# Attention heads: output and sums in one PSUM bank, a third bank for the scores, the multiply on GpSimd one head later

## The diff under test

The raw output and the sums of a head share bank 7, and the scores of the exponentials get banks 4, 5 and 6. The maxima are turned into the first maxima bank, and the products that write that bank wait for the split. ScalarE copies the sums to SBUF in pair 3, VectorE inverts them there, and GpSimd multiplies at the start of the head after, ahead of its additions. The sums over keys of tiles 12 to 15 all move to pair 1 of the next head. In the last head VectorE adds tiles up to 13 (before, up to 11), and all its sums over keys come after the values.

```diff
+    LAST_PE_TILES = [14, 15]
+    LAST_ADDS = range(2, LAST_PE_TILES[0])
-    TURN_PAIR, SUM_PAIR = 5, 2
+    TURN_PAIR, TILE_SUM_PAIR, SUM_PAIR, COPY_PAIR = 5, 1, 2, 3
+    E_BANKS = 3
+    FREED_BY_SPLIT = 2 * TURN_PAIR - (NT - AHEAD) + 2
...
-    p_a, p_b = banks[:, 0:4, :].rearrange("p (b c) q -> p b c q", b=2), banks[:, 4:6, :]
-    p_o, p_d = banks[:, 6, :], banks[:, 7, 0:QC]
-    p_inv = banks[:, 7, QC:2 * QC]
+    p_a, p_b = banks[:, 0:4, :].rearrange("p (b c) q -> p b c q", b=2), banks[:, 4:4 + E_BANKS, :]
+    p_o, p_d = banks[:, 7, 0:QC], banks[:, 7, QC:2 * QC]
+    p_turned = p_a[0:NQ, 0, 0, 0:P]
...
         def invert_piece(h, n):
             cols = slice(n * PIECE, (n + 1) * PIECE)
-            dve.wait_ge(den_done, h + 1)
-            dve.reciprocal(p_inv[:, cols], p_d[:, cols]).then_inc(inverted, 1)
-
-        def normalise(h):
-            dve.wait_ge(o_raw_done, h + 1)
-            wait(dve, o_stored, 16 * N_STORES * h)
-            dve.wait_ge(inverted, PIECES * (h + 1))
-            dve.tensor_tensor(o_out[:], o_raw[:, h % 2], p_inv, ALU.mult).then_inc(o_norm, 1)
+            wait(dve, o_norm, h)
+            dve.wait_ge(den_copied, h + 1)
+            dve.reciprocal(rden[:, cols], den[:, cols]).then_inc(inverted, 1)
...
+                    if kt == 2 * COPY_PAIR and c == 0 and h > 0:
+                        wait(act, inverted, PIECES * (h - 1))
+                        act.wait_ge(den_done, h)
+                        act.activation(den[:], p_d, ACT.Copy).then_inc(den_copied, 1)
...
-                    act.activation(ex[:, kt % RING, c * 512:(c + 1) * 512], p_b[:, c, :], ACT.Exp,
+                    act.activation(ex[:, kt % RING, c * 512:(c + 1) * 512], p_b[:, half % E_BANKS, :], ACT.Exp,
                                    scale=SCALE).then_inc(exp_done, 1)
...
+        def normalise(h):
+            pool.wait_ge(o_raw_done, h + 1)
+            wait(pool, o_stored, 16 * N_STORES * h)
+            pool.wait_ge(inverted, PIECES * (h + 1))
+            pool.tensor_tensor(o_out[:], o_raw[:, h % 2], rden[:], ALU.mult).then_inc(o_norm, 1)
+
         for h in range(H - 1):
+            if h > 1:
+                normalise(h - 2)
             for n, (k, odd) in enumerate(POOL_ADDS):
...
+            if r == FREED_BY_SPLIT:
+                pe.wait_ge(m_split, 2 * h)
...
         def turn_minus_max(h):
-            wait(pe, o_norm, h - 1)
+            if h > 0 and h + 1 < H:
+                pe.wait_ge(a_used, SLOTS * h + FREED_BY_SPLIT - 1)
             wait(pe, nm_done, h)
-            pe.transpose(p_d[0:NQ, 0:P], nm[:, h % 2, :], id_f[:]).then_inc(turned, 1)
+            pe.transpose(p_turned, nm[:, h % 2, :], id_f[:]).then_inc(turned, 1)
...
-            wait(pe, exp_done, 2 * (NT * h + kt) + c - 1)
-            pe.matmul(p_b[:, c, :], ka[h % U][0:ROWS + 2, kt * P:(kt + 1) * P],
+            half = 2 * (NT * h + kt) + c
+            wait(pe, exp_done, half - E_BANKS + 1)
+            pe.matmul(p_b[:, half % E_BANKS, :], ka[h % U][0:ROWS + 2, kt * P:(kt + 1) * P],
...
+        def sum_tiles(h):
+
+            for kt in PE_TILES:
+                sum_over_keys(ex[:, kt % RING, :]).then_inc(tile_summed, 1)
...
+        def sums_of_last_head():
+
+            h = H - 1
+            pe.wait_ge(added_dve, len(LAST_ADDS))
+            sum_over_keys(acc[:, h % 2, 0], start=True)
+            sum_over_keys(acc[:, h % 2, 1])
+            for kt in LAST_PE_TILES:
+                mm = sum_over_keys(ex[:, kt % RING, :], stop=(kt == LAST_PE_TILES[-1]))
+            mm.then_inc(den_done, 1)
...
+                if j == COPY_PAIR:
+                    wait(pe, den_copied, h)
                 if PAIRS * h + j > 0:
                     values_of_pair(PAIRS * h + j - 1)
                 if j == TURN_PAIR and h + 1 < H:
                     turn_minus_max(h + 1)
+                if j == TILE_SUM_PAIR and h > 0:
+                    sum_tiles(h - 1)
                 if j == SUM_PAIR and h > 0:
                     sums_added_up(h - 1)
         values_of_pair(PAIRS * H - 1)
-        sums_added_up(H - 1)
+        sums_of_last_head()
```

More of the change, by code:

```diff
@@ L665, in attention @@
     o_raw = T("o_raw", [P, 2, QC], F32)
-    rden_last = T("one_over_sum_of_last_head", [P, QC], F32)
+    den = T("sum", [P, QC], F32)
+    rden = T("one_over_sum", [P, QC], F32)
     o_out = T("o_out", [P, QC], F32)
-    p_a, p_b = banks[:, 0:4, :].rearrange("p (b c) q -> p b c q", b=2), banks[:, 4:6, :]
-    p_o, p_d = banks[:, 6, :], banks[:, 7, 0:QC]
-    p_inv = banks[:, 7, QC:2 * QC]
+    p_a, p_b = banks[:, 0:4, :].rearrange("p (b c) q -> p b c q", b=2), banks[:, 4:4 + E_BANKS, :]
+    p_o, p_d = banks[:, 7, 0:QC], banks[:, 7, QC:2 * QC]
+    p_turned = p_a[0:NQ, 0, 0, 0:P]
     wo_hi_done, wo_split = S("wo_hi_done"), S("wo_split")
@@ L679, in attention @@
     b_done, exp_done, pv_done = S("exp_scores_done"), S("exp_done"), S("tile_done")
+    tile_summed = S("tile_summed")
     added, added_dve = S("pool_added"), S("dve_added")
-    den_done, inverted = S("sum_done"), S("sum_piece_inverted")
+    den_done, den_copied, inverted = S("sum_done"), S("sum_copied"), S("sum_piece_inverted")
     o_raw_done, o_norm, o_stored = S("o_raw_done"), S("o_normalised"), S("o_stored")
@@ L744, in _ @@
                 load_rows(sp, d, h + U - 1, qa[u], ka[u], qk_loaded[u])
-            if h > 0:
-                store(h - 1)
+            if h > 1:
+                store(h - 2)
             if h + 1 < H:
                 load_max_rows(h + 1)
+        store(H - 2)
         sp.wait_ge(o_stored, 16 * N_STORES * (H - 1))
@@ L766, in split_minus_max @@
             dve.wait_ge(turned, h + 1)
-            dve.tensor_copy(m_hi[:], p_d[0:NQ, 0:P]).then_inc(m_split, 1)
+            dve.tensor_copy(m_hi[:], p_turned).then_inc(m_split, 1)
             dve.wait_ge(m_split, 2 * h + 1)
-            dve.tensor_tensor(m_lo[:], p_d[0:NQ, 0:P], m_hi[:], ALU.subtract).then_inc(m_split, 1)
+            dve.tensor_tensor(m_lo[:], p_turned, m_hi[:], ALU.subtract).then_inc(m_split, 1)
         def add_tile(k):
-            tiles, dst = EVEN if k in EVEN else ODD, acc[:, (H - 1) % 2, k % 2]
-            fresh = k == tiles[1]
-            if k == EVEN[1]:
+            dst = acc[:, (H - 1) % 2, k % 2]
+            fresh = k < 4
+            if k == LAST_ADDS[0]:
                 dve.wait_ge(den_done, H - 2)
             if not fresh:
-                dve.wait_ge(added_dve, adds_until(k) - 2)
+                dve.wait_ge(added_dve, k - 3)
             dve.wait_ge(exp_done, 2 * (NT * (H - 1) + k + 1))
-            first = ex[:, tiles[0] % RING, :] if fresh else dst
+            first = ex[:, (k - 2) % RING, :] if fresh else dst
             dve.tensor_tensor(dst, first, ex[:, k % RING, :], ALU.add).then_inc(added_dve, 1)
@@ L812, in _ @@
                     minus_max(h + 1)
-                if j == INVERT_PAIRS[-1] and h > 0:
-                    normalise(h - 1)
                 if h == H - 1:
                     for kt in (2 * j, 2 * j + 1):
-                        if kt in EVEN[1:] + ODD[1:]:
+                        if kt in LAST_ADDS:
                             add_tile(kt)
@@ L823, in _ @@
         dve.tensor_tensor(last_block(o_lo, 0), last_block(oT, 0), last_block(o_hi, 0), ALU.subtract).then_inc(last_lo_done, 1)
+        dve.wait_ge(o_norm, H - 1)
         dve.wait_ge(den_done, H)
-        dve.reciprocal(rden_last[:], p_d).then_inc(inverted, 1)
+        dve.reciprocal(rden[:], p_d).then_inc(inverted, 1)
         dve.wait_ge(pv_done, NT * H)
@@ L828, in _ @@
         dve.wait_ge(inverted, PIECES * (H - 1) + 1)
-        dve.tensor_tensor(o_out[:], p_o[:, 0:QC], rden_last[:], ALU.mult).then_inc(o_norm, 1)
+        dve.tensor_tensor(o_out[:], p_o, rden[:], ALU.mult).then_inc(o_norm, 1)
         dve.wait_ge(last_hi_done, 1)
@@ L846, in _ @@
                         act.wait_ge(pv_done, NT * h)
-                        act.activation(o_raw[:, (h - 1) % 2], p_o[:, 0:QC], ACT.Copy).then_inc(o_raw_done, 1)
+                        act.activation(o_raw[:, (h - 1) % 2], p_o, ACT.Copy).then_inc(o_raw_done, 1)
+                    if kt == 2 * COPY_PAIR and c == 0 and h > 0:
+                        wait(act, inverted, PIECES * (h - 1))
+                        act.wait_ge(den_done, h)
+                        act.activation(den[:], p_d, ACT.Copy).then_inc(den_copied, 1)
                     old = NT * h + kt - RING
@@ L850, in _ @@
                         act.wait_ge(pv_done, old + 1)
-                        if old % NT in EVEN + ODD and old // NT == H - 1:
+                        if old // NT == H - 1:
                             act.wait_ge(added_dve, adds_until(old % NT))
-                        elif old % NT in EVEN + ODD:
+                        elif old % NT in PE_TILES:
+                            act.wait_ge(tile_summed, len(PE_TILES) * (old // NT) + PE_TILES.index(old % NT) + 1)
+                        else:
```

(34 more changed lines are left out.)

## The program it belongs to

```python
def _L0_attn_ref(x, Wq, bq, Wk, bk, Wv, bv, Wo, bo):
    B, L, E, H = (2, 1024, 512, 16)
    HD = E // H
...
    scale = 1.0 / np.sqrt(HD)
    scores = jnp.einsum('bhsd,bhed->bhse', q, k) * scale
    attn = jax.nn.softmax(scores, axis=-1)
    out = jnp.einsum('bhse,bhed->bhsd', attn, v)
    out = out.transpose(0, 2, 1, 3).reshape(b, l, e)
    return out @ Wo.T + bo
...
x = L0_attn_x          # 4 x 2048 x 512
x = x + 0.5 * _L0_ffn_ref(_layernorm(x, axis=-1), L0_ffn_weight_q, L0_ffn_weight_scale, L0_ffn_bias)
x = x + _L0_attn_ref(_layernorm(x, axis=-1), L0_attn_Wq, L0_attn_bq, L0_attn_Wk, L0_attn_bk, L0_attn_Wv, L0_attn_bv, L0_attn_Wo, L0_attn_bo)
x = x + 0.5 * _L0_ffn_ref(_layernorm(x, axis=-1), L0_ffn_weight_q, L0_ffn_weight_scale, L0_ffn_bias)
```

## Baseline

| What | Value |
|---|---|
| Median of 3 runs | 721.07 us (719.11 to 766.44) |
| The profiled execution's own time | 719.37 us |
| Span of its slowest core | 717.5 us |
| TensorE busy (matmuls) | 656.5 us, 91% |
| VectorE / ScalarE / GpSimd busy | 519.8 / 372.6 / 512.8 us |
| From one head's copy of the raw output (405.82 us) to the next (434.25 us) | 28.43 us |
| First scores of a pair without sums (405.62 us) to those of the next (408.85 us) | 3.23 us |
| The same for a pair with sums (401.53 to 405.62 us) | 4.09 us |

### Its profile

One profiled execution on the slowest core, in us unless ns is written; L12 is line 12 of the kernel. 1 busy time (PEld: TensorE's weight loads), 2 busy tenths in 40 slices (PEclk: granted clock), 3 DMA queues, 4 the chain that ended last, 5 costly groups with the idle time before them and its releaser, 6 DMA issues. The chain is left out here.

```text
span 717.5 us, 15434 instructions; the slowest of 8 cores (714.6 to 717.5 us)
## 1 busy us (share of the span) xinstructions
PE 656.5 (91%) x4703; PEld 396.7 (55%) x4712; DVE 519.8 (72%) x747; ACT 372.6 (52%) x692; POOL 512.8 (71%) x264
## 2 busy tenths in 40 slices
PE   0589999899799999999999999999999999899874
PEld 0157776678555555555555555555555555455641
DVE  3898779757767778678687776786786877545675
ACT  2653334211146666566666666665665667754333
POOL 1975778746688779779788797797797977910245
PEclk9999999999869999999999999999999999999875
DMA  8900324463560220202203302122033000000011
GB/s 237 307 18 0 119 91 160 174 193 125 140 162 2 67 62 22 69 24 61 68 10 69 73 9 68 37 47 68 10 72 70 10 1 11 9 1 9 0 45 74
DMA packets 23694, 50.09 MB, mean 70 GB/s; under 512 B 4064, under 2 KB 6880, under 8 KB 22176
## 3 DMA queue, kind: packets, MB, share of 16 engines
q1 hardware_dynamic: 23616, 49.11, 24.3%
HBM read 31.79 MB, written 14.68 MB: 65 GB/s over the span
## 5 line engine op out<-in xcount | busy, mean ns | idle before, releaser
L856 ACT ACTIVATE p_exponentials<-banks 128x512 f32<-128x512 f32 x512 | 278.2, 595 | 159.2 <-PE banks L905 158.7
L183 DVE TENSOR_REDUCE maxima<-banks 128x1 f32<-128x1024 f32 x240 | 283.1, 1211 | 105.6 <-PE banks L172 105.3
L882 POOL TENSOR_TENSOR p_exp_sums<-p_exp_sums,p_exponentials 128x1024 f32<-128x1024 f32 x120 | 282.0, 2403 | 0.4 <-ACT p_exponentials L856 0.4
L913 PE MATMUL banks<-p_exponentials,v 128*32 128x256 f32 x2048 | 143.5, 386 | 0.0
L882 POOL TENSOR_TENSOR p_exp_sums<-p_exponentials 128x1024 f32<-128x1024 f32 x30 | 70.9, 2382 | 72.4 <-ACT p_exponentials L856 72.4
L905 PE MATMUL banks<-p_q_rows,p_k_rows 98*128 98x512 f32 x256 | 96.9, 439 | 3.1 <-ACT p_exponentials L856 3.0
L905 PE MATMUL banks<-rows_of_head 98*128 98x512 f32 x256 | 98.2, 446 | 0.4 <-ACT p_exponentials L856 0.4
L913 PEld LDWEIGHTS banks<-p_exponentials,v 128*32 128x32 f32 x2048 | 53.7, 109 | 54.7 <-issue 32.7
L172 PE MATMUL banks<-p_k_rows,p_q_rows 96*128 96x512 f32 x256 | 71.0, 398 | 0.1
L905 PEld LDWEIGHTS banks<-p_q_rows,p_k_rows 98*128 98x128 f32 x256 | 43.0, 187 | 50.0 <-issue 46.0
L905 PEld LDWEIGHTS banks<-rows_of_head 98*128 98x128 f32 x256 | 44.2, 191 | 46.9 <-issue 42.0
(11 more groups left out here) (129 smaller groups left out, 802.0 us busy)
## 6 DMA issues: line engine op xcount, KB each, us to landing
p_k_rows<-scratch_k SPq DMA_DIRECT2D x24, 256.0 KB, 4.7
rows_of_head<-scratch_k SPq DMA_DIRECT2D x21, 256.0 KB, 4.6
scratch_k<-p_rotated_hi SPq DMA_DIRECT2D x8, 512.0 KB, 3.4
scratch_k<-p_rotated_then_lo SPq DMA_DIRECT2D x8, 512.0 KB, 3.4
p_cos_sin_cos<-in_rope SPq DMA_DIRECT2D x4, 768.0 KB, 9.5
rows_of_head<-scratch_q SPq DMA_DIRECT2D x24, 128.0 KB, 4.8
p_q_rows<-scratch_q SPq DMA_DIRECT2D x24, 128.0 KB, 4.8
x<-in_x SPq DMA_DIRECT2D x8, 256.0 KB, 12.1
```

The lines of the kernel that those rows point to most:

```text
L183: dve.tensor_reduce(mx[:, h % 2, r // 2, r % 2:r % 2 + 1], scores, AX.XY, ALU.max).then_inc(used, 1)
L856: act.activation(ex[:, kt % RING, c * 512:(c + 1) * 512], p_b[:, c, :], ACT.Exp, scale=SCALE).then_inc(exp_done, 1)
L882: pool.tensor_tensor(dst, first, ex[:, k % RING, :], ALU.add).then_inc(added, 1)
L913: mm = pe.matmul(p_o[c * HD:(c + 1) * HD, 0:QC], v_all[:, kt, h * HD:(h + 1) * HD], ex[:, kt % RING, c * QC:(c + 1) * QC], start=(kt == 0) ...
```

## Timing with the edit

The edit saved 1.2% of the run time.

The changed kernel takes 711.6 us (median of 4 runs, 711.0 to 712.2) against 720.8 us before: the ratio is 0.9884, with a 95% interval of 0.9865 to 0.9903. It is 8 to 9 us faster, beyond the noise, and by less than 2%. In some runs the cores of one die show a lower granted clock than the others and the kernel takes longer, so the ratio leaves the run of 766.44 us before out. The spans of the changed kernel's cores go from 706.5 to 710.7 us, of the kernel before from 714.6 to 717.5 us.

What follows compares the result with a forecast made beforehand. TensorE was taken to bound the attention heads. Thirteen heads give 11 us, heads 0 and 14 some 4 us, the last head costs about 1.5 us: 720.5 - 13.5 = 707 us, range 700 to 716 us.

Steps and rivals of the forecast that it cites:

- the largest term of the sum: Thirteen heads: pairs 7, 0, 1 and 2 keep 1.16 us, pairs 3 to 6 lose about 0.3; 0.85 us a head, 11 us.
- The main cause: Odd tile's second score matmul on TensorE: two banks make it need the second exponential's bank, three the one before.
- The size of the wait: Second load of the odd tile's scores, 0.30 us idle: about 0.29 us a pair goes, 2.3 us a head of eight pairs.
- The price of the turn: Pairs 3 to 6: TensorE's products must wait for VectorE's split of the maxima; they gain nothing and lose about 0.3 us.
- Heads 0 and 14: Heads with less VectorE work at the turn: some 4 us more gained.
- The last head: Two more VectorE additions and 0.86 us of sums at its tail: gains nothing, about 1.5 us back.
- GpSimd has room: GpSimd between additions ending at 430.94 us and the next head's at 435.88 us: a 128x256 multiply takes an estimated 0.6 us.

## Looking back

### Why the prediction was right, and where it missed

The forecast was 707 us, that is 13.5 us less than before. Measured were 711.6 us, some 9 us less: the direction holds and the time lies in the range of 700 to 716 us. But the largest term of the sum, 0.85 us for each of 13 heads, was more than twice the 0.35 us that a head became shorter.

**The main cause holds.** The kernel is faster because the third score bank takes away a wait of TensorE. The second product of the odd tile's scores needed the bank that the pair's second exponential was still reading. With three banks it needs an earlier one. With the changed kernel put back to two banks and nothing else altered, the profiled execution took 726.8 us where that of the changed kernel took 712.2 us, and a head 28.98 us instead of 28.10 us. The rest of the change, with two banks and the turned maxima in a bank of their own, took 719.6 us, nearly the time before (ratio 0.9961, interval 0.9928 to 0.9994).

**The size of the wait was the step that failed.** The prediction took the 0.30 us idle time of the weight load as 0.29 us of each pair, four pairs of which would keep it: 1.16 us. A pair gained 0.18 us (3.23 to 3.05 us), four pairs 0.70 us. The idle time belonged to the load queue. The matmul rows had what it cost: from the odd tile's scores to the values it took 0.72 us before and takes 0.56 us now. A gain of 0.29 us would have left 0.43 us there, less than the 0.56 us that two such products and the change to the values still take with no wait in front of them. At that place the work changes from weights of 128 columns to weights of 32 columns in four column groups, and the first such load still starts 0.36 us after the load before it is done. The Trainium skill, "TensorEngine Tiling (Array Packing)", Key Properties, says that a change of tiling mode drains TensorE; the 0.36 us agrees with that, though no run here separates the drain from the streaming of the last product.

**The price of the turn was right in size.** It was forecast that pairs 3 to 6 gain nothing and lose 0.3 us, since the turned maxima lie in a maxima bank and the next products wait until VectorE has split them into a high and a low part. They lost 0.33 us (12.92 to 13.25 us). With the turn, the split and the transfers of the maxima left out, the kernel took 701.6 us and a head 27.25 us instead of 28.10 us, so the new wait gives back 0.85 us of the 1.4 us (eight pairs of 0.18 us) that the third bank brings in a head; another 0.2 us goes in pair 4 (3.25 instead of 3.05 us), where the inversions fill VectorE. What is left is the 0.35 us by which the 13 heads became shorter. The reason given, a VectorE without a gap through inversions and maxima, was only partly right: with the inversions moved behind the turn VectorE had a gap, TensorE's wait stayed at 0.58 us, and a head took 28.10 us as before. The wait comes from the order of two maxima ahead of the split.

**Heads 0 and 14 were right in size, in part by luck.** Some 4 us were forecast for them together, for less VectorE work at the turn. From the copy in head 14 to that in head 15 the time fell by 2.69 us. No products wait for a split there, but most of the gain has another cause: where there are no maxima left to compute, TensorE waits for ScalarE. The scores waited 0.60 us for the exponentials before and wait 0.37 us after, and a pair fell from 3.23 to 2.74 us. With the changed kernel put back to two banks that stretch took 28.37 us, so the third bank brings it. Head 0, from its first scores to its copy, fell by 2.85 us, of which 1.7 us are sums that moved behind the copy, so about 1.1 us were gained. That makes 3.8 us, but 1.2 to 1.35 us of it were lost ahead of head 0: the products for head 1's maxima wait for head 0's split, which the prediction did not count.

**The last head cost less.** About 1.5 us were set aside for two more additions and the later sums; from the last copy to the end it is 0.3 us on the slowest core and 0.4 us in the mean of the eight.

**GpSimd has room** was right: the multiply takes 0.75 us (0.6 us estimated), with 3.79 us idle behind it. What the prediction passed over is that, with the inverses in SBUF, the multiply had to leave VectorE. It counted the 0.42 us that VectorE saves; with the multiply put back on VectorE the kernel took 876.8 us.

### What to carry to other kernels

Idle time of a weight load is no idle time of the matmuls: read what a wait costs from the starts of the matmuls ahead of it and after it, and put in for the new state what the same change of operands measures elsewhere. A bank won by sharing has its price where the evicted tile goes; here the new wait ahead of the reused bank gave back 0.85 of 1.4 us in each head, so look at what the engine that frees it does just before. Before an operand moves from PSUM to SBUF, ask what GpSimd is doing while VectorE reads it together with another one.

### What the runs showed of the hardware

A VectorE multiply of 128x256 with both inputs in SBUF stood still while GpSimd added tiles in SBUF: 0.42 us with one input in PSUM, 10.22 us with the inverses in SBUF and nothing else changed, and 8.99 us in the changed kernel with the multiply put back on VectorE. It ended 0.28 us after the last of a row of eight additions in both. The last multiply of either kernel, with both inputs in SBUF too and no addition on GpSimd, took 0.43 us. The Trainium skill, "SBUF — State Buffer", Who interferes with whom, says that a VectorE instruction with two SBUF inputs contends with a GpSimd instruction that reads SBUF. The Trainium skill, "SBUF — State Buffer", SBUF: two separate sides, says that the one that starts first keeps the ports for its whole instruction. The traces agree on the contention. If the ports came free when the addition then running ended, the wait would be 2.4 us at the most, the length of one addition; measured were about 9 and 10 us, past the ends of several additions, and the measurement decides. The reciprocals, with one SBUF input, took 0.54 us beside the same additions and were not held up.

It hit the kernel as TensorE's time: in both kernels a head grew to about 40 us. In the changed kernel with the multiply on VectorE, TensorE waited 8.77 us in the head shown, and behind that wait its granted clock was 0.50, the lower of its two levels (1.2 GHz), from 420 to 426 us, after 1.00 from 399 to 410 us. The four products for maxima behind the wait took 2.04 us, where they take 1.15 us without such a wait. Over whole executions the clock of the cores fell from 0.97 to between 0.84 and 0.88.
